# Filler products on TensorE and newly woven step orders in a two-layer audio tower

## The chip, the cores and the metric

The kernel runs on all 8 NeuronCores of one Trainium2 chip, as one program that every core executes on its own data. The metric is the device time of the slowest core in microseconds, and the median of several executions is given. A profile shows one execution on its slowest core; the cores do not talk to each other.

## The reference

The input x holds 32 clips of 375 frames with 64 channels. Cut to what matters:

```python
h = tok(x)                       # 9-tap convolution to 128 channels, scaled by the
                                 # norm of each window, tanh, bias, relu: 367 tokens
h = h + attn0(layernorm(h))      # two 2-layer MLPs (hidden 512) give embs and K|Q,
                                 # A = softmax(Q K'), out = A embs
h = h + ffn0(layernorm(h))       # second layernorm, x_attn = n W' + b + x, then
                                 # fc1 (512) gelu fc2, next, gelu (first expert)
h = h + attn1(layernorm(h))      # 8 heads of 16, softmax, output projection
h = h + ffn1(layernorm(h))       # top-2 of 8 experts, hidden 256, computed densely
```

## The kernel before, in words

Each core computes four of the 32 clips, called batches 0 to 3. A batch goes through three streams of steps: "a" (convolution, attn0, ffn0), "b" (attn1) and "c" (ffn1). Tokens lie in three chunks of 124 (372 columns). Batches 0 and 2 use the buffers of one lane, batches 1 and 3 those of another; a step is named by stream and batch, so that `b1.st3` is the fourth transposed-score step of attn1 of batch 1. A further stream "s" (`s0`) splits weights into a high and a low float32r part and computes two side products: `s0.kb` (L976 to L984, sixteen products with one column each) and `s0.ob` (L986 to L990).

Every engine runs one fixed list of steps, written out in full in `ORDER` (L90 to L207): four lists, for GpSimd, TensorE, ScalarE and VectorE. `weave` takes the next step of a stream in the order of the list, and an engine issues its instructions strictly in that order; waits on semaphores inside a step hold up everything listed after it. SyncE issues the loads at the start in a fixed order (L579 to L592): x of batch 0, the convolution's weights, small weights, x of batch 1, then the weights of the later stages; the stores follow at the end of each batch.

Steps that the text below follows:

- `a.window` on VectorE (`a0.squares`, L516 to L519) or GpSimd (batches 1 to 3) makes running sums of squares; TensorE's `a.window` (L723) turns them with one-column products by `ONE`; VectorE and GpSimd make the scale from it (L1281 to L1287, L608). `ONE` is set by GpSimd at L695, and TensorE's list starts with a wait for it (L1061).
- `a.conv`, `a.conv/1`, `a.conv/2` (L736) are five float32 products 128x124 by 128x128 for each chunk; each float32 product stands as two records in the trace. ScalarE's `a.tanh` (L1073) needs all three chunks and the scale.
- `a.norm1` (L1293, L1294, L1261 to L1268), a GpSimd power (L608) and `a.scale1` (L1301) make the first layernorm; `a.turn1` (L745) transposes it on TensorE; ScalarE makes its high part (L1078), VectorE the low part (L1308).
- `a.hid0` to `a.hid3` and `a.hid0/e` to `a.hid3/e` are three float32r products each (L707 to L709, high by high, low by high, high by low), into three PSUM banks in turn; VectorE leaves a `hid` bank by two operations (L1315, L1318), ScalarE a `hid/e` bank by one (L1087). `a.queries` and `a.keys` (twelve products each) read what VectorE left.
- `a.turn2`, `a.attn`, `a.fc1`, `a.fc2`, `a.last` are ffn0; `b.qk`, `b.s` (scores, whose maxima VectorE takes at L1461), `b.st` (transposed scores, whose exponentials ScalarE takes at L1208), `b.av` (L930), `b.ctx`, `b.ctxT`, `b.proj` are attn1; `c.turn2`, `c.router`, `c.p`, `c.q` (first expert layer), `c.e` (second layer, L1052, accumulated by VectorE at L1551) are ffn1.
- `PC` is a pair of PSUM banks that the "c" stream of batches 0 to 2 uses, and before them the two side products. `k.w2_out` counts VectorE's accumulations in a "c" stream; `c.turn2` of batches 1 and 2 waits for all of the previous batch's.

Of the kernel before, what the change touches and what calls it, by code (L numbers as in the profile page):

```python
# [33 lines left out]
D = 128  # L34
# [18 lines left out]
ET_HEADS = 5  # L53
LANES = 2
# [19 lines left out]
def offsets(parts):  # L74
    at, n = {}, 0
    for name, width in parts:
# [38 lines left out]
        b1.s10 b0.st6/2 b0.st7 b1.s10/1 b0.st7/1 b1.s11 b0.st7/2 b1.s11/1 b0.av1 b1.maxT b0.av1/1 b0.av1/2
        b1.st0 b1.st0/1 b0.ctx b1.st0/2 b1.st1 b1.st1/1 b1.st1/2 b0.ctxT b1.st2 b1.st2/1 b1.st2/2 b0.proj
        b1.st3 b1.st3/1 b1.st3/2 b1.st4 b1.st4/1 b1.st4/2 b1.av0 b1.av0/1 b1.av0/2 b1.st5 b1.st5/1 a2.window
        b1.st5/2 b1.st6 c0.turn2 b1.st6/1 b1.st6/2 a2.conv b1.st7 c0.router a2.conv/1 b1.st7/1 b1.st7/2
        c0.first b1.av1 a2.conv/2 c0.combT b1.av1/1 b1.av1/2 c0.bias b1.ctx c0.p0 c0.e0 c0.e0/1 b1.ctxT
        c0.e0/2 a2.turn1 b1.proj c0.q0 c0.p1 a2.hid0 a2.hid0/e a2.hid1 c0.e1 c0.e1/1 c0.e1/2 a2.hid1/e  # L120
        a2.hid2 a2.hid2/e a2.hid3 a3.window a3.conv a3.conv/1 a3.conv/2 a2.hid3/e a2.queries a2.queries/1
        a2.queries/2 a2.queries/3 a2.keys c0.q1 a2.keys/1 a2.keys/2 a2.keys/3 c0.p2 c0.e2 c0.e2/1 c0.e2/2
        a3.turn1 a2.emb a2.emb/1 a3.hid0 a3.hid0/e a2.emb/2 a3.hid1 a3.hid1/e a3.hid2 a2.scores a3.hid2/e
        a3.hid3 a3.hid3/e a3.queries a3.queries/1 a3.queries/2 a3.queries/3 a3.keys a3.keys/1 a3.keys/2
        a3.keys/3 a3.emb a3.emb/1 a3.emb/2 a2.probsT a3.scores c0.q2 a2.attend a2.attend/1 a2.attend/2
        a3.probsT c0.p3 c0.e3 c0.e3/1 c0.e3/2 a3.attend a3.attend/1 a3.attend/2 c0.q3 c0.p4 c0.e4 a2.turn2
        c0.e4/1 c0.e4/2 c0.q4 a2.attn c0.p5 c0.e5 c0.e5/1 c0.e5/2 a2.fc1_0 c0.q5 a2.fc1_1 c0.p6 c0.e6
        c0.e6/1 c0.e6/2 c0.q6 a3.turn2 a2.fc1_2 c0.e7 c0.e7/1 c0.e7/2 a3.attn a2.fc1_3 a2.fc2 a2.fc2/1
        c1.turn2 a3.fc1_0 a3.fc1_1 c1.router a2.fc2/2 a2.fc2/3 a3.fc1_2 a3.fc1_3 a3.fc2 c1.first a2.last
# [12 lines left out]
        b3.st3 b3.st3/1 b3.st3/2 b2.ctxT b3.st4 b3.st4/1 b3.st4/2 b2.proj b3.av0 b3.av0/1 b3.av0/2 b3.st5
        b3.st5/1 b3.st5/2 b3.st6 c2.turn2 b3.st6/1 b3.st6/2 c2.router b3.st7 b3.st7/1 b3.st7/2 c2.first
# [3 lines left out]
        c3.e0/1 c3.e0/2 c2.e5 c3.q0 c2.e5/1 c3.p1 c3.e1 c3.e1/1 c3.e1/2 c3.q1 c2.e5/2 c2.q5 c3.p2 c3.e2  # L147
# [17 lines left out]
        a2.emb a3.hid1/e a3.hid2/e a3.hid3/e c0.p2 a3.queries a2.exp a3.keys a3.emb a2.probsT a2.probsT/2
# [88 lines left out]
def tower_kernel(nc, x, weights, split_w, cols, rows, ffw, out):  # L254
    with ExitStack() as ctx:
# [1409 lines left out]
```

## Time and profile before

| | us |
|---|---|
| median of 3 executions | 338.09 |
| lowest and highest of the 3 | 337.65, 339.74 |
| the profiled execution | 340.2 |
| its span, first to last instruction, slowest core (5) | 338.4 |
| spans of the 8 cores | 334.2 to 338.4 |
| TensorE busy on core 5 | 306.4 (91%) |

The time of an execution is that of its slowest core, and in the profiled one 1.8 us lie around that core's span. PEclk in the profile is the share of TensorE's full clock that was granted: 1.00 is 2.4 GHz, 0.50 is 1.2 GHz.

### The profile page before, as it was taken

How to read it: one execution, taken by the hardware profiler on the slowest of the kernel's cores; microseconds unless marked ns; L12 is line 12 of the kernel's file. 1: busy time of each engine (PE TensorE's matmuls, PEld its weight loads, DVE VectorE, ACT ScalarE, POOL GpSimd, SP SyncE). 2: the span in 40 equal slices, each digit the busy share in tenths (PEclk: the TensorE clock that was granted, in tenths of full speed). 3: DMA queues.
4: the chain of work that ended last, by engine and by line, in shares of the span. 5: the costliest groups of instructions: out<-in, count | busy, mean ns of one | idle time of the engine just before them, and what ended most of it. 6: DMA issues, size and time to landing. Idle time of an engine off the chain costs nothing.

```text
span 338.4 us, 5406 instructions; the slowest of 8 cores (334.2 to 338.4 us)
## 1 busy us (share of the span) xinstructions
PE 306.4 (91%) x1978; PEld 257.7 (76%) x1978; DVE 217.6 (64%) x657; ACT 173.4 (51%) x355; POOL 73.1 (22%) x122
## 2 busy tenths in 40 slices
PE   1979899879798998999999999999999999989993
PEld 1979798747565555889999898789986455889993
DVE  2266566555999683587674784789999535565433
ACT  0242174645644657833336647677428768365430
POOL 1623251012746205114400110156400000010000
PEclk9976999799999999999999999999999997999998
DMA  6990000000000000000000000000000000000001
GB/s 136 279 310 29 0 2 1 2 0 0 2 2 0 0 2 0 0 2 3 1 0 2 0 2 23 2 0 2 0 3 1 0 2 22 2 0 2 0 3 44
DMA packets 3618, 7.45 MB, mean 22 GB/s; under 512 B 460, under 2 KB 2568, under 8 KB 3336
## 3 DMA queue, kind: packets, MB, share of 16 engines
q1 hardware_dynamic: 3592, 7.11, 7.5%
q8 instruction: 16, 0.26, 0.3%
q14 instruction: 10, 0.08, 0.1%
HBM read 6.35 MB, written 0.75 MB: 21 GB/s over the span
## 4 chain that ended last, share of the span: by engine, by line
PE 67%; DVE 19%; ACT 8%; issue 2%; POOL 1%; DMA 1%; SPq 0%; DVEq 0%; ACTq 0%
PE PC L1052 8%; PE P L707 6%; ACT ET L1208 6%; PE P L709 6%; PE P L708 5%; DVE MX L1461 5%; PE P L930 5%; PE P L736 4%; PE P L948 3%; PE P L1052 3%; PE P L791 3%; PE P L911 3%; PE PC L707 2%; PE P L851 2%; PE P L819 2%
## 5 line engine op out<-in xcount | busy, mean ns | idle before, releaser
L1461 DVE TENSOR_REDUCE MX<-P 124x1 f32<-124x367 f32 x96 | 45.2, 530 | 5.4 <-PE P L911 5.1
L1208 ACT ACTIVATE ET<-P 124x372 f32<-124x372 f32 (+1 forms) x96 | 39.7, 496 | 5.9 <-PE P L948 4.7
L1239 ACT ACTIVATE G<-PC,C 128x372 f32<-128x372 f32 x48 | 26.7, 570 | 26.2 <-PE PC L709 25.9
L1052 PE MATMUL PC<-W,G 128*124 128x128 f32 x288 | 38.1, 275 | 0.9 <-ACT G L1239 0.4
L1052 PEld LDWEIGHTS PC<-W,G 128*124 128x124 f32 x288 | 35.7, 186 | 2.5 <-ACT G L1239 1.5
L948 PE MATMUL P<-Q,KZ 128*124 128x372 f32 (+1 forms) x96 | 32.8, 394 | 2.0 <-ACT ET L1208 0.9
L911 PE MATMUL P<-KZ,Q 128*124 128x372 f32 x96 | 28.9, 364 | 2.2 <-DVE MX L1461 0.9
L608 POOL TENSOR_TENSOR smA<-smA,EXPO 124x3 f32<-124x3 f32 (+1 forms) x12 | 12.2, 1013 | 83.0 <-DVE smA L1359 44.6
L948 PEld LDWEIGHTS P<-Q,KZ 128*124 128x124 f32 (+1 forms) x96 | 16.4, 182 | 14.9 <-ACT ET L1208 6.3
L1182 ACT ACTIVATE QKL<-P,C 128x372 fp32r<-128x372 f32 x32 | 19.7, 662 | 14.8 <-PE P L709 12.7
L1551 DVE SCALAR_TENSOR_TENSOR HC<-PC,CB,HC 124x128 f32<-124x128 f32 x72 | 20.8, 344 | 8.5 <-PE PC L1052 8.3
L608 POOL TENSOR_TENSOR smB<-smB,EXPO 124x3 f32<-124x3 f32 x8 | 6.8, 855 | 85.0 <-DVE smB L1268 85.0
L911 PEld LDWEIGHTS P<-KZ,Q 128*124 128x124 f32 x96 | 16.7, 184 | 8.6 <-DVE MX L1461 6.7
L707 PE MATMUL PC<-XHc,WH 128*128 128x372 f32 x48 | 19.4, 404 | 1.4 <-DVE HC L1551 1.2
L930 PE MATMUL P<-ET,V 124*32 124x372 f32 (+1 forms) x192 | 17.7, 494 | 2.1 <-ACT ET L1208 2.0
L1087 ACT ACTIVATE E1t<-P,C 128x372 f32<-128x372 f32 x16 | 9.0, 572 | 18.2 <-PE P L709 18.2
L685 POOL TENSOR_SCALAR KZ<-QKL,C 128x372 fp32r<-128x372 f32 x32 | 18.1, 578 | 0.0
L736 PE MATMUL P<-W,XX 128*124 128x128 f32 x120 | 17.4, 310 | 0.0
L736 PEld LDWEIGHTS P<-W,XX 128*124 128x124 f32 x120 | 16.6, 220 | 0.6 <-issue 0.6
L709 PE MATMUL PC<-XHc,WL 128*128 128x372 f32 x48 | 16.2, 338 | 0.0
L708 PE MATMUL PC<-XLc,WH 128*128 128x372 f32 x48 | 16.2, 338 | 0.0
L1239 ACT ACTIVATE G<-P,C 128x372 f32<-128x372 f32 x16 | 9.0, 570 | 14.0 <-PE P L709 14.0
(224 smaller groups left out, 721.7 us busy)
## 6 DMA issues: line engine op xcount, KB each, us to landing
WS<-in_split_w SPq DMA_DIRECT2D x1, 1536.0 KB, 15.2
W<-in_weights SPq DMA_DIRECT2D x1, 1280.0 KB, 19.2
WS<-in_split_w SPq DMA_DIRECT2D x2, 512.0 KB, 7.2
XX<-in_x SPq DMA_DIRECT2D x8, 95.5 KB, 6.5
FW<-in_ffw SPq DMA_DIRECT2D x1, 514.5 KB, 11.0
out<-HC SPq DMA_DIRECT2D x4, 124.0 KB
W<-in_weights SPq DMA_DIRECT2D x1, 384.0 KB, 9.7
W<-in_weights SPq DMA_DIRECT2D x1, 320.0 KB, 4.6
```

The lines of the kernel that those rows point to most:

```text
L707: pe.matmul(o, wt[0], xt[0], start=first, stop=False)
L708: pe.matmul(o, wt[0], xt[1], start=False, stop=False)
L709: return pe.matmul(o, wt[1], xt[0], start=False, stop=last)
L736: mm = pe.matmul(tm(1, l.P)[:, c, :], l.XX[:, c * TP + 2 * j:c * TP + 2 * j + TP], w("conv", j), start=(j == 0), stop=(j == NPAIR - 1))
L911: pe.matmul(l.P[0:TP, (1 + u) % 3, 0:NT], chunk(l.Q[:, h // 2, :], c), l.KZ[:, h, :], start=True, stop=True).then_inc(l.s1_mm.sem, 1)
L930: mm = pe.matmul(l.P[32 * j:32 * j + 32, 0, 0:NT], l.V[0:keys(k), k, 4 * q + j, :], l.ET[0:keys(k), (4 * q + j) % ET_HEADS, k, :], start=( ...
L948: pe.matmul(l.P[0:keys(k), st_bank(i), 0:NT], chunk(l.KZ[:, h, :], k, keys(k)), l.Q2[:, h // 2, :], start=True, stop=True).then_inc(l.st_m ...
L1052: mm = pe.matmul(tm((e + 1) % 2, k.PC)[:, c, :], chunk(k.G1[:, (2 * e + j) % 4, :], c), w("w2", 2 * e + j), start=(j == 0), stop=(j == 1))
L1208: s.activation(l.ET[0:rows, h % ET_HEADS, k, :], l.P[0:rows, st_bank(i), 0:NT], ACT.Exp, scale=FACTOR).then_inc(l.exp1.sem, 1)
L1239: s.activation(k.G1[:, t % 4, :], k.PC[:, bank, 0:NT], ACT.Gelu, bias=col("b1", t))\
L1461: v.tensor_reduce(l.MX[:, u // CH, u % CH:u % CH + 1], l.P[0:TP, (1 + u) % 3, 0:L], AX.X, ALU.max)\
L1551: last = v.scalar_tensor_tensor(out=k.HC[:, c, :], in0=tm((e + 1) % 2, k.PC)[:, c, :], scalar=k.CB[:, c, e:e + 1], in1=k.HC[:, c, :], op0= ...
```

## The change

A filler is one float32 product of ones by ones (128x128 by 128 columns, both operands the constant `ONE` read with stride 0) into bank 0 of `PC`; nothing reads its result. Fourteen are issued right after TensorE's first wait (for `ONE`) and ahead of its list. Twelve more are steps `c0.f0` to `c0.f11` of batch 0's "c" stream, six are steps `c2.f0` to `c2.f5` of batch 2's; the first of these six waits for batch 1's last accumulation, as `c2.turn2` did and does. So that fillers do not overwrite `s0.kb`'s result, that result moves to bank 1 of `PC`, and `s0.ob`, which writes bank 1, now waits until it has been read (`sides` at 2).

```diff
+WARM_UP, FILLERS = 14, (12, 0, 6, 0)
...
+            ones = ONE[:, :].to_broadcast([128, D])
+            def filler():
+                pe.matmul(PC[:, 0, 0:D], ones, ones, start=True, stop=True)
...
-                        mm = pe.matmul(PC[:, 0, i:i + 1], WS[:, at:at + D], col("bk1", j), start=(j == 0), stop=(j == 3))
+                        mm = pe.matmul(PC[:, 1, i:i + 1], WS[:, at:at + D], col("bk1", j), start=(j == 0), stop=(j == 3))
...
                 pe.wait_ge(rest_loaded.sem, 16)
+                pe.wait_ge(sides.sem, 2)
...
             def pe_c(b):
                 (l, n), (k, m) = ab_of(b), c_of(b)
+                for i in range(FILLERS[b]):
+                    yield f"c.f{i}"
+                    if i == 0 and m > 0:
+                        pe.wait_ge(k.w2_out.sem, k.w2_out.before(m))
+                    filler()
...
             pe.wait_ge(consts_set.sem, 1)
+            for _ in range(WARM_UP):
+                filler()
...
-                v.tensor_tensor(BK[:, :], PC[:, 0, 0:2], C[:, C_AT["bk2"][0]:C_AT["bk2"][1]], ALU.add)\
+                v.tensor_tensor(BK[:, :], PC[:, 1, 0:2], C[:, C_AT["bk2"][0]:C_AT["bk2"][1]], ALU.add)\
```

All four lists of `ORDER` are new; they hold the same steps as before and the fillers. The parts that the text below speaks of:

```diff
     "gpsimd": """
-        a0.window a0.root b1.presets b0.presets a1.window a0.rstd1 a1.root s0.k2/0 s0.k2/1 a1.rstd1 a1.bias
+        b1.presets a0.window a0.root b0.presets a1.window a0.rstd1 a0.bias s0.k2/0 s0.k2/1 a1.root a1.rstd1
...
     "tensor": """
-        a0.window a0.conv a0.conv/1 a0.conv/2 a1.window a1.conv a1.conv/1 a1.conv/2 a0.turn1 s0.kb a0.hid0
-        a0.hid0/e a0.hid1 a0.hid1/e a0.hid2 a0.hid2/e a0.hid3 a0.hid3/e a0.queries a0.queries/1 a0.queries/2
-        a0.queries/3 a1.turn1 a0.keys a0.keys/1 a0.keys/2 a1.hid0 a1.hid0/e a0.keys/3 a0.emb a1.hid1
+        c0.f0 a0.window a0.conv a0.conv/1 a0.conv/2 a1.window a1.conv a1.conv/1 a0.turn1 a1.conv/2 a0.hid0
+        a0.hid0/e a0.hid1 s0.kb a0.hid1/e a0.hid2 a0.hid2/e a0.hid3 a0.hid3/e a0.queries a0.queries/1
+        a0.queries/2 c0.f1 a0.queries/3 a0.keys a0.keys/1 a0.keys/2 a0.keys/3 a1.turn1 a0.emb a0.emb/1
...
+        a1.emb a0.attend a0.attend/1 a0.attend/2 a1.emb/1 a1.emb/2 a1.scores c0.f2 c0.f3 s0.ob a0.turn2
...
+        a0.fc2/1 a0.fc2/2 a1.turn2 a0.fc2/3 c0.f4 a1.attn a0.last c0.f5 c0.f6 a1.fc1_0 a1.fc1_1 a1.fc1_2
+        a1.fc1_3 a1.fc2 a1.fc2/1 a1.fc2/2 a1.fc2/3 b0.turn1 a1.last c0.f7 b0.qk0 b0.qk0/k b0.qk1 b0.qk1/k
+        b0.qk2 b0.qk2/k b0.qk3 b0.qk3/k c0.f8 b0.values b0.s0 b0.s0/1 b0.s1 b0.s1/1 b1.turn1 b0.s2 b0.s2/1
...
+        b1.qk1/k b0.s8/1 b1.qk2 b0.s9 b0.s9/1 c0.f9 b0.s10 b1.qk2/k b1.qk3 b0.s10/1 b0.s11 b0.s11/1 b1.qk3/k
...
+        b0.st5/2 c0.f10 b0.st6 b1.s8 b0.st6/1 b1.s8/1 b1.s9 b0.st6/2 b0.st7 b1.s9/1 b1.s10 b0.st7/1 b1.s10/1
...
+        b1.st1/1 b1.st1/2 b0.ctxT b1.st2 b1.st2/1 b1.st2/2 b0.proj b1.st3 c0.f11 b1.st3/1 b1.st3/2 b1.st4
...
+        b2.av1/1 b3.st1/2 b3.st2 b2.av1/2 b3.st2/1 b3.st2/2 b2.ctx b3.st3 b3.st3/1 b3.st3/2 c1.e7/2 b3.st4
+        b2.ctxT b3.st4/1 b3.st4/2 c2.f0 b2.proj b3.av0 b3.av0/1 b3.av0/2 b3.st5 b3.st5/1 c2.f1 c2.f2 c2.f3
+        c2.f4 b3.st5/2 b3.st6 c2.f5 c2.turn2 b3.st6/1 b3.st6/2 c2.router b3.st7 b3.st7/1 b3.st7/2 c2.first
...
     "scalar": """
-        a0.tanh s0.k1 a0.turn1 s0.e1 a1.tanh s0.k2 a0.hid0/e a0.hid1/e a0.hid2/e a0.hid3/e a0.queries
+        a0.tanh s0.k1 s0.e1 a0.turn1 s0.k2 a0.hid0/e a0.hid1/e a1.tanh a0.hid2/e a0.hid3/e a0.queries
...
     "vector": """
-        a0.squares a0.window a0.clamp a0.norm1 a0.scale1 s0.hid/0 a1.window a1.clamp a0.turn1 s0.hid/1 s0.kb
-        a0.hid0 a0.hid1 a0.hid2 s0.kb/1 a1.norm1 a0.hid3 a1.scale1 a1.turn1 a1.hid0 a1.hid1 a1.hid2
+        a0.squares a0.window a0.clamp a0.norm1 a1.window a0.scale1 s0.hid/0 s0.hid/1 s0.kb a0.turn1 a0.hid0
+        a0.hid1 s0.kb/1 a1.clamp a0.hid2 a0.hid3 a1.norm1 a1.scale1 a1.turn1 a0.queries a0.keys a1.hid0
...
-        b3.maxT/3 b2.ctx b2.proj b2.norm2 c1.e7 b2.scale2 c2.router c2.x_low c2.top2 c2.rank c2.combT b3.ctx
+        c1.e6 b3.maxT/3 b2.ctx c1.e7 b2.proj b2.norm2 b2.scale2 c2.router c2.x_low c2.top2 c2.rank c2.combT
```

## Rows read from the trace of the kernel before

**Rows 1.** Spans of the cores, with the mean granted TensorE clock of each.

```profile
core 4: 334.2 us, clock 0.985
core 5: 338.4 us, clock 0.970
```

**Rows 2.** Page of core 5: busy time by engine, TensorE's busy tenths in 40 slices.

```profile
PE 306.4 (91%) x1978; PEld 257.7 (76%) x1978; DVE 217.6 (64%) x657; ACT 173.4 (51%) x355; POOL 73.1 (22%) x122
...
PE   1979899879798998999999999999999999989993
```

**Rows 3.** Stretches, core 5: length; busy PE, PEld, DVE, ACT, POOL; PEclk, DMA share, GB/s.

```profile
7.28:14.90 7.62, 7.62 (x36) 7.44 (x36) 2.38 (x4) 0.00 (x0) 5.67 (x11) 1.00 0.98 252
19.20:21.50 2.30, 0.01 (x1) 0.00 (x0) 1.28 (x8) 0.00 (x0) 0.87 (x1) 0.95 0.98 365
21.50:31.30 9.80, 9.74 (x38) 9.73 (x39) 5.39 (x14) 3.97 (x8) 3.41 (x3) 0.50 0.45 135
62.20:65.60 3.40, 3.40 (x15) 2.78 (x15) 2.02 (x5) 2.29 (x4) 0.00 (x0) 0.50 0.00 0
284.10:287.50 3.40, 3.40 (x15) 2.14 (x18) 2.24 (x8) 2.95 (x5) 0.00 (x0) 0.50 0.00 0
```

**Rows 4.** Timeline of core 5, TensorE: start, length, line, operands.

```profile
7.28 1.37 PE L723 MATMUL P<-ONE,E1t 128*124 128x1 f32 x6 [7.28 <-DVE E1t L519]
8.51 6.40 PE L736 MATMUL P<-W,XX 128*124 128x128 f32 x30
15.03 0.81 PE L723 MATMUL P<-ONE,E1t 128*124 128x1 f32 x6
15.70 3.52 PE L736 MATMUL P<-W,XX 128*124 128x128 f32 x30
22.20 3.42 PE L983 MATMUL PC<-C,WS 128*128 128x1 f32 x16
```

**Rows 5.** Timeline of core 5, all engines, up to 36.5 us.

```profile
0.85 0.10 POOL L695 MEMSET ONE<- 128x1 f32 x1
...
10.56 0.40 POOL L666 MEMSET V<- 124x360 f32 x1
...
11.64 0.55 DVE L1287 TENSOR_SCALAR smA<-smA 124x3 f32<-124x3 f32 x1
...
14.01 0.96 POOL L519 TENSOR_TENSOR E1t<-E1t 64x372 f32<-64x372 f32 x1
...
14.99 1.28 ACT L1073 ACT_TABLE_LOAD   x1 [14.99 <-PE P L736]
...
16.28 0.88 ACT L1073 ACTIVATE TOK<-P,smA 124x128 f32<-124x128 f32 x3
...
20.55 0.86 DVE L1301 TENSOR_SCALAR NA<-HA,mvA,smA 124x128 f32<-124x128 f32 x3 [0.98 <-POOL smA L608]
...
23.54 0.55 DVE L1308 TENSOR_TENSOR XLa<-P,XHa 128x372 fp32r<-128x372 f32 x1
...
34.57 0.60 DVE L1318 SCALAR_TENSOR_TENSOR K1L<-P,NBK,K1H 128x372 fp32r<-128x372 f32 x1
...
35.99 0.54 PE L745 MATMUL P<-W,NA 124*128 124x124 f32 x3
```

**Rows 6.** Timeline of core 4, 20 to 34 us.

```profile
21.27 1.85 PE L983 MATMUL PC<-C,WS 128*128 128x1 f32 x16
...
23.70 0.50 PE L707 MATMUL P<-XHa,WH 128*128 128x372 f32 x1 [0.59 <-DVE XLa L1308]
...
32.12 0.61 DVE L1318 SCALAR_TENSOR_TENSOR K1L<-P,NBK,K1H 128x372 fp32r<-128x372 f32 x1
...
33.55 0.54 PE L745 MATMUL P<-W,NA 124*128 124x124 f32 x3
```

**Rows 7.** Timeline of core 5, TensorE, 276 to 289 us.

```profile
277.18 2.08 PE L930 MATMUL P<-ET,V 124*32 124x372 f32 x24 [0.20 <-ACT ET L1208]
...
286.27 2.66 PE L930 MATMUL P<-ET,V 124*32 124x372 f32 x24
```

More of the change, by code:

```diff
@@ L115 @@
[L115 to L129, printed above, removed]
@@ new lines @@
+        b0.st7/2 b1.s11 b1.s11/1 b0.av1 b0.av1/1 b1.maxT b0.av1/2 b1.st0 b1.st0/1 b0.ctx b1.st0/2 b1.st1
+        b1.st1/1 b1.st1/2 b0.ctxT b1.st2 b1.st2/1 b1.st2/2 b0.proj b1.st3 c0.f11 b1.st3/1 b1.st3/2 b1.st4
+        b1.st4/1 b1.st4/2 b1.av0 b1.av0/1 b1.av0/2 b1.st5 b1.st5/1 a2.window b1.st5/2 b1.st6 c0.turn2
+        a2.conv b1.st6/1 c0.router b1.st6/2 b1.st7 a2.conv/1 b1.st7/1 b1.st7/2 c0.first a2.conv/2 b1.av1
+        c0.combT b1.av1/1 b1.av1/2 c0.bias b1.ctx c0.p0 c0.e0 c0.e0/1 c0.e0/2 b1.ctxT a2.turn1 c0.q0 b1.proj
@@ new lines @@
+        c0.p1 c0.e1 a2.hid0 c0.e1/1 c0.e1/2 a2.hid0/e a2.hid1 a2.hid1/e c0.q1 c0.p2 a3.window a3.conv
+        a2.hid2 a2.hid2/e a2.hid3 a3.conv/1 a2.hid3/e a3.conv/2 a2.queries a2.queries/1 a2.queries/2
+        a2.queries/3 a2.keys a2.keys/1 a2.keys/2 c0.e2 c0.e2/1 c0.e2/2 a2.keys/3 a3.turn1 a2.emb a2.emb/1
+        a3.hid0 a2.emb/2 a3.hid0/e a3.hid1 a3.hid1/e a3.hid2 a2.scores a3.hid2/e a3.hid3 a3.hid3/e
+        a3.queries a3.queries/1 a3.queries/2 a3.queries/3 a3.keys a3.keys/1 a3.keys/2 a3.keys/3 a3.emb
@@ L192 @@
-        c0.router c0.x_low c0.top2 c0.rank c0.combT a2.norm1 c0.bias b1.ctx a2.scale1 c0.e0 a2.turn1 b1.proj
-        a2.hid0 a2.hid1 a2.hid2 a2.hid3 a3.window a3.clamp b1.norm2 c0.e1 a3.norm1 a2.queries a3.scale1
-        a3.turn1 a2.keys a3.hid0 a3.hid1 a3.hid2 a2.scores a2.scores/1 a2.scores/2 a3.hid3 a3.queries
-        a3.keys a2.probsT a3.scores a3.scores/1 a3.scores/2 a2.recip c0.e2 a2.attend a2.moments2 a3.probsT
-        a3.recip a2.scale2 a2.scale3 c0.e3 a3.attend a3.moments2 c0.e4 a2.attn c0.e5 a3.scale2 b1.scale2
@@ new lines @@
+        b1.s5/1 b1.s6 b1.s6/1 b1.s7 b1.s7/1 b1.s8 b1.s8/1 b1.s9 b1.s9/1 b1.s10 b1.s10/1 b1.s11 b1.s11/1
+        b1.maxT b1.maxT/0 b1.maxT/1 b1.maxT/2 b1.maxT/3 b0.ctx b0.proj b0.norm2 b0.scale2 a2.window a2.clamp
+        c0.router c0.x_low c0.top2 c0.rank c0.combT a2.norm1 c0.bias b1.ctx a2.scale1 c0.e0 a2.turn1 b1.proj
+        a2.hid0 c0.e1 a2.hid1 a3.window a2.hid2 a2.hid3 a3.clamp a3.norm1 a3.scale1 a3.turn1 a3.hid0
+        a2.queries a2.keys a3.hid1 a3.hid2 c0.e2 a3.hid3 a2.scores a2.scores/1 a2.scores/2 b1.norm2
@@ new lines @@
+        a3.queries a3.keys a2.probsT a3.scores a3.scores/1 a3.scores/2 a2.recip a2.attend a2.moments2
+        a3.probsT c0.e3 a2.scale2 a2.scale3 a3.recip a3.attend a3.moments2 c0.e4 a2.attn c0.e5 a3.scale2
+        a3.scale3 b1.scale2 c0.e6 c0.e7 a3.attn c1.router c1.x_low c1.top2 c1.rank a2.last c1.combT
+        a2.result b2.norm1 c1.bias a3.last b2.scale1 a3.result c1.e0 b3.norm1 b2.turn1 b3.scale1 b2.qk0
+        b2.qk0/k b2.qk1 b3.turn1 b2.qk1/k b2.qk2 c1.e1 b2.qk2/k b2.qk3 b2.qk3/k b2.s0 b2.s0/1 b3.qk0 b2.s1
```

138 lines of the change are left out of this document (65 added, 73 removed).

## The prediction

> **What bounds the kernel now.** I read the spans of the cores first [rows 1]: cores 4 and 5 run the same program and differ by 4.2 us, and the slower one has the lower mean clock, 0.970 against 0.985. The reader is to see that the time of the slowest core is partly a matter of clock. Then the page's busy times and slices [rows 2]: TensorE is busy for 306.4 of 338.4 us, with 9 in nearly every slice behind the first third. So it is the bound, the time lost early is hardly won back later, and its 32.0 idle us lie mostly in the first 120. Then the stretches [rows 3]: on core 5 the granted clock is 0.50 (1.2 GHz) from 21.5 to 31.3, from 62.2 to 65.6 and from 284.1 to 287.5, and 1.00 (2.4 GHz) elsewhere while products run. The first of these follows 2.30 us in which TensorE did nothing. Last the timeline of the start [rows 4]: the convolution of batch 0 and that of batch 1 are the same fifteen products (30 records), yet take 6.40 and 3.52 us; the one-column products ahead of them take 1.37 and 0.81. So the array starts at the low level and reaches the high one only near 14.5 us, although the clock's row reads 1.00 from the beginning. I go by the durations.
>
> The Trainium skill, page "TensorE: Matmul & The Clock Gate", section "What's actually happening", says that the low clock is the default and that activity releases it; its section "Seeing it yourself" warns that the recorded clock events can be unreliable. The trace agrees with both by the pair 6.40 and 3.52 under a recorded 1.00. What the recorded clock alone would make of the change is the second rival.
>
> **The change, step by step, on core 5.**
>
> *A. The fifteen fillers at the start* (fourteen and `c0.f0`). A filler has the shape of a convolution product without its accumulation, so 6.40/15 = 0.427 us at the low clock and 3.52/15 = 0.235 at the high one [rows 4]. `ONE` is ready at 0.95 [rows 5]; fifteen at the low clock end at 0.95 + 6.40 = 7.35, against a first product at 7.28. They lie in idle time; at worst they delay the start by 0.1 us here and some 0.5 on cores that start earlier, less if the clock rises on the way. What is queued behind them is all of TensorE's list. I take 0.
>
> With the array at the high clock from 7.3 on, `a0.window` saves 1.37 - 0.81 = 0.56 and `a0.conv` 6.40 - 3.52 = 2.88; the convolution would end near 11.6 instead of 14.99. The other input of `a0.tanh`, the scale, is ready at 11.64 + 0.55 = 12.19 [rows 5], and 0.56 earlier for the earlier window, 11.63. The two meet, so ScalarE's table load starts at 11.7 instead of 14.99: 3.3 us. The bounds are 0 (the clock does not rise before 14 anyway) and 3.4.
>
> *B. From the layernorm to the keys.* The chain from the table load to `a0.scale1`'s end, 20.55 + 0.86 = 21.41, is ScalarE, VectorE and GpSimd; it keeps its length and ends at 18.1. Meanwhile TensorE is out of work: batch 1's window sums end at 14.01 + 0.96 = 14.97 on GpSimd, of which moving one of two sets of presets away gives back some 0.8 (0.40 for its first fill [rows 5] and about as much for the two others), so 14.2. From 11.6 to 14.2 TensorE idles: a new hole of 2.6 us. `a1.window` and two chunks (0.81 + 2/3 x 3.52 = 3.2) end at 17.4, in time for `a0.turn1` at 18.1; the third chunk fills the wait behind it. The low half of the transposed input ends 24.09 - 21.41 = 2.7 behind `a0.scale1` today [rows 5]; the new list puts both weight splits ahead of it instead of batch 1's clamp, and I keep 2.7: `a0.hid0` starts at 20.8. It starts behind `s0.kb` today, which ends at 25.62, and at 23.70 on core 4, where `s0.kb` takes 1.85 instead of 3.42 [rows 4, 6]. `s0.kb` is now behind `a0.hid1`, in VectorE's shadow.
>
> The hidden stage ends with VectorE's last L1318 at 35.17 on core 5 and 32.73 on core 4 [rows 5, 6], 9.6 and 9.0 behind `hid0`. Eight VectorE operations of 0.6 to 0.62, a first triple of about 0.5 and 0.7 of small steps make 6.2 at the high clock, since `a1.norm1` moves from the middle to the end: 20.8 + 6.2 = 27.0. Batch 1 pays for it: its layernorm now starts there, and the same chain took batch 0 21.41 - 17.16 = 4.2 us from tanh's end (16.28 + 0.88) on. So `a1.turn1` is at 31.2 instead of 35.99. By then the new list has done all twelve products of `a0.keys`, which stand behind it today: 12 x 0.235 x 372/512 = 2.05 (a float32 product passes 128 columns four times). The lead there is 35.99 - 31.2 + 2.05 = 6.9 us on core 5; on core 4, which starts 0.5 earlier, 33.55 - 30.7 + 2.05 = 4.9. I take 6.9; the bounds are 2 (the hole, first rival) and 8.
>
> *C. The low stretch at 62.2.* Its 3.40 us at half speed cost at most 1.7. `c0.f2` to `c0.f6` are placed among the waits ahead of it, five at 0.235 = 1.2, mostly idle time. Net 0.9 gained, between -1.2 and 1.7.
>
> *D. The low stretch at 284.1.* The attend step takes 2.66 in it and 2.08 just before [rows 7], 0.58; six float32r triples' products there lose 6 x 0.17 = 1.0 at most. The six `c2` fillers cost 6 x 0.235 = 1.4 where ScalarE is busy for 2.95 of 3.40 us [rows 3]; half on the path, 0.7. Net 0.7 gained, between -1.4 and 1.6. The wait that comes with `c2.f0` (for batch 1's last accumulation) holds `b2.proj` and `b3.av0` on TensorE; VectorE has that accumulation behind `b2.ctx`, while TensorE still has a transpose and two score products to do. I cost it at nothing; if VectorE is late, it costs about 1 us.
>
> *E. `c0.f1` and `c0.f7` to `c0.f11`*, six at 0.235 = 1.4; most stand where VectorE or ScalarE sets the pace. I take 0.4, between 0 and 1.4. `s0.ob`'s new wait is for a result long read.
>
> *F. All other reorderings.* Of 32.0 idle us, 7.28 lie ahead of the first product and 2.30 in the hole; the rest is 22 us, of which the reordering may win or lose a fifth, 4 us. No row says which; I take 0.
>
> Sum on core 5: 6.9 + 0.9 + 0.7 - 0.4 = 8.1, a span of 330.3; core 4 gains 4.9 + 0.9 - 0.7 - 0.4 = 4.7 and ends at 329.5. The cores meet. With 1.8 around the span the profiled execution of 340.2 becomes 332.1. The median of 338.09 lies 2.1 under that execution, presumably with less time at the low clock; this part is gone afterwards, so I forecast 331.8 for the median, 1.9% less.
>
> **The rivals.** *First: the clock falls in the new hole.* TensorE idles from 11.6 to 14.2 and then issues one-column products; after 2.30 idle us it fell today [rows 3]. Then `a1.conv` runs at half speed ahead of `a0.turn1`: `a1.window` 1.37 and two chunks 4.27 end at 19.8, 1.7 later, and part of the hidden stage is slow too, some 2 us more. Lead 6.9 - 3.7 = 3.2: 335.5. For it: the hole is as long as today's. Against: VectorE, not TensorE, then bounds the hidden stage.
>
> The same page of the Trainium skill, section "HAM oscillation — how this bites in real kernels", says that the slow start is paid again after each burst that ends in a wait. That the fall behind 2.30 idle us repeats this here, the trace agrees.
>
> *Second: the start is already at the full clock*, as the recorded 1.00 says [rows 3]. Then A gives nothing, and 3.3 of the gain go: 335.1. Against it: 6.40 and 3.52 for the same products.
>
> *Third, on the other side: the low stretch is not avoided but begins earlier and lasts.* It is the hole again, with the 9.80 us of 0.50 that core 5 has today [rows 3] now from 14.2 to 24: then both convolution and hidden stage are slow, the lead at `a1.turn1` is gone, and the seventeen fillers behind the start, at 0.235, lie on a full TensorE: 338.1 + 4.0 = 342.1. It decides for slower from the point where the lead is under 4.0. Against it: the third chunk and the hidden triples follow each other closely there, and such work brought the clock back by 31.3 today.
>
> *Fourth: the reordering wins as well*, 4 us of step F: 327.8.
>
> **How the numbers follow.** Forecast 0.55 (own range 329 to 334.5); first rival 0.16, second 0.06, third 0.11, fourth 0.12. A measurement of this kernel can tell about 1% from no change, 334.7 to 341.5. Faster: 0.55 + 0.12 = 0.67 and a little of the first, less what a bad F takes from the forecast: 0.67. Same: most of the first two and of the third: 0.25. Slower: 0.08. The range from 327 to 338.5 leaves out the third rival and the tails.
>
> **What would show it.** Right: L736's first thirty records take about 3.5 us; the table load at 11.7; granted clock 1.00 from 21 to 31 on all cores; `a1.turn1` at 31; spans of all cores within 2 us of each other near 330. Wrong: 0.50 between 14 and 20 (first or third rival), an early lead that is lost by 140 us (F), or fillers behind which ScalarE or VectorE sit idle (C to E).

## The result, and the profile after

The changed kernel takes 329.37 us (median of 4 executions, 329.30 to 330.48). Beside runs of the kernel before on the same chip the ratio of the times is 0.973, with a 95% interval of 0.969 to 0.977: 2.7% faster. In a second measurement it was 0.971 (0.9685 to 0.974). Some executions of any of these kernels run slower, with a lower granted clock on one die; the ratios leave them out, among them three of the four executions of "start only" below (347.5 to 347.8) and three of the five of "no steps" (343.1 to 361.8).

The first view, as [rows 1], is that of the cores in the profiled execution, which took 329.31 us:

```profile
core 0: 325.5 us, clock 0.991
...
core 5: 324.8 us, clock 0.997
...
core 7: 327.3 us, clock 0.980
```

The slowest core is now core 7; core 5, slowest before with 338.4 us, is 13.6 us shorter. The spans still differ by 3.1 us, and the slowest core has again the lowest mean clock. The page of core 7, as [rows 2], with the granted clock by slices below TensorE's busy tenths:

```profile
PE 306.5 (94%) x2042; PEld 262.6 (80%) x2042; DVE 217.2 (66%) x657; ACT 175.2 (54%) x355; POOL 74.1 (23%) x122
...
PE   8799998897988998999999999999999999999993
...
PEclk9879999999997999999999999999999999999998
```

Busy time is what it was, 306.5 against 306.4 us, though 32 fillers (64 more records) are in it; it is idle time and time at the low clock that went. Ahead of the last slice, in which no product is left, the clock's row has two dips, in the second and third slice and in the thirteenth. The timeline of core 7 at the start, against [rows 4, 5] (start, length, engine, line, what; in brackets the idle time ahead and who ended it):

```profile
1.00 6.53 PE L717 MATMUL PC<-ONE 128*128 128x128 f32 x30 [1.00 <-POOL WARM L698]
...
5.61 0.54 DVE L521 TENSOR_TENSOR E1t<-E1t 64x372 f32<-64x372 f32 x1
...
7.37 0.71 PE L731 MATMUL P<-ONE,E1t 128*124 128x1 f32 x6
...
7.94 3.52 PE L744 MATMUL P<-W,XX 128*124 128x128 f32 x30
...
11.53 1.28 ACT L1090 ACT_TABLE_LOAD   x1 [11.53 <-PE P L744]
12.62 0.96 POOL L521 TENSOR_TENSOR E1t<-E1t 64x372 f32<-64x372 f32 x1
...
13.63 1.12 PE L731 MATMUL P<-ONE,E1t 128*124 128x1 f32 x6 [2.17 <-POOL E1t L521]
...
14.61 4.61 PE L744 MATMUL P<-W,XX 128*124 128x128 f32 x20
```

The first line is the fifteen fillers, 0.435 us each: the array is at the low level (on core 5 they take 5.82 us, so there it rises on the way). The fourth is batch 0's convolution, 3.52 us where it was 6.40. The fifth is the table load, at 11.53 where it was 14.99. Then the new hole: TensorE waits 2.17 us for batch 1's window sums, and what follows is slow, twenty records of the next convolution in 4.61 us where 3.52 would do for thirty. The stretches of core 7, as [rows 3] (length; busy PE, PEld, DVE, ACT, POOL; granted clock; DMA share; GB/s):

```profile
1.00:7.40 6.40, 6.39 (x32) 6.40 (x32) 2.28 (x8) 0.00 (x0) 1.50 (x5) 1.00 0.69 151
11.50:13.90 2.40, 0.27 (x3) 0.27 (x3) 0.08 (x1) 2.35 (x5) 1.92 (x3) 1.00 1.00 206
13.97:20.80 6.83, 6.83 (x34) 6.83 (x34) 4.55 (x18) 1.71 (x4) 3.00 (x3) 0.50 1.00 338
20.80:31.00 10.20, 9.87 (x66) 9.57 (x66) 7.49 (x23) 4.04 (x9) 3.82 (x4) 1.00 0.46 142
58.80:62.20 3.40, 3.40 (x21) 3.03 (x20) 2.27 (x12) 2.11 (x4) 0.41 (x1) 1.00 0.00 0
99.30:102.70 3.40, 2.38 (x10) 1.35 (x9) 3.40 (x9) 3.23 (x6) 2.96 (x6) 1.00 0.00 0
102.70:106.10 3.40, 3.40 (x12) 3.40 (x12) 2.34 (x5) 2.78 (x7) 0.36 (x1) 0.50 0.00 0
272.00:279.00 7.00, 6.80 (x51) 4.08 (x50) 3.96 (x14) 5.83 (x13) 0.00 (x0) 1.00 0.01 2
```

The hidden stage from 20.8 on, the work near 60 and that near 275 now run at the full clock. Instead core 7 has 0.50 for 6.83 us behind the hole, and for 3.40 us from 102.7 on, where nothing was slow before. Over the eight cores of this execution the clock falls at the hole on cores 3, 4 and 7, near 102 on cores 0, 1, 2 and 7, and on cores 5 and 6 not at all while products are left. The wait itself does not tell the cores apart: it is 2.06 to 2.31 us on all eight, and 2.17 on core 6 as on core 7. In the second profile of the same kernel it is 2.17 to 3.80, and the clock falls there on five cores. Why it falls behind one such wait and not behind another, these rows do not show.

How far a core has come is read from two operations that every kernel has, VectorE's last step of ffn0 for batches 1 and 3 (`HN`). On core 5 of the kernel before, on core 5 of the changed one and on its core 7 they are, in that order:

```profile
84.13 0.56 DVE L1389 TENSOR_TENSOR HN<-HA,EMB 124x384 f32<-124x384 f32 x1 [0.59 <-ACT EMB L1136]
...
220.69 0.56 DVE L1389 TENSOR_TENSOR HN<-HA,EMB 124x384 f32<-124x384 f32 x1
```

```profile
30.86 0.54 PE L753 MATMUL P<-W,NA 124*128 124x124 f32 x3
...
75.04 0.56 DVE L1406 TENSOR_TENSOR HN<-HA,EMB 124x384 f32<-124x384 f32 x1 [0.59 <-ACT EMB L1153]
...
210.12 0.55 DVE L1406 TENSOR_TENSOR HN<-HA,EMB 124x384 f32<-124x384 f32 x1
...
244.13 0.98 DVE L1490 TENSOR_TENSOR Q<-P,Q 128x372 fp32r<-128x372 f32 x2
```

```profile
32.35 0.54 PE L753 MATMUL P<-W,NA 124*128 124x124 f32 x3
...
76.52 0.56 DVE L1406 TENSOR_TENSOR HN<-HA,EMB 124x384 f32<-124x384 f32 x1 [0.59 <-ACT EMB L1153]
...
212.75 0.55 DVE L1406 TENSOR_TENSOR HN<-HA,EMB 124x384 f32<-124x384 f32 x1
```

Core 5 is 9.1 us ahead at batch 1's `HN`. From there to batch 3's it takes 210.12 - 75.04 = 135.1 us where it took 136.6, 1.5 less, and from there to the end of its span (338.4 and 324.8) 3.0 less. The three parts make the 13.6. Core 7 is 1.48 behind core 5 at the first `HN`, by the hole, and 1.15 more at the second, by the stretch at 102.7: that makes 2.6, its distance to core 5 at the end (2.5). Cores 0, 1 and 2, which have only the second stretch, take 136.2 from `HN` to `HN` like core 7; cores 3, 4 and 6 take 135.0 to 135.1 like core 5. So a fall of 3.40 us at 102 costs 1.15 us on a core.

### The profile page after: what moved, and what is told of

It is laid out like the page before. It is cut to its first block, busy times and chain, and to the rows that moved or that the text cites. A ratio compares the mean times of both kernels' runs of the same rounds, so it can differ in the third digit from the quotient of the medians.

```text
span 327.3 us, 5532 instructions; the slowest of 8 cores (324.2 to 327.3 us)
## 1 busy us (share of the span) xinstructions
PE 306.5 (94%) x2042; PEld 262.6 (80%) x2042; DVE 217.2 (66%) x657; ACT 175.2 (54%) x355; POOL 74.1 (23%) x122
## 4 chain that ended last, share of the span: by engine, by line
PE 72%; DVE 14%; ACT 7%; POOL 3%; issue 2%; DVEq 0%; POOLq 0%
PE PC L1067 9%; PE P L956 6%; PE P L709 6%; PE P L711 5%; PE P L710 5%; PE P L938 5%; PE P L744 4%; PE P L919 4%; DVE MX L1478 3%; PE P L1067 3%; PE P L799 3%; PE PC L717 3%; PE PC L709 2%; ACT ET L1225 2%; PE PC L711 2%; PE PC L710 2%
## 5 line engine op out<-in xcount | busy, mean ns | idle before, releaser
L919 PE MATMUL P<-KZ,Q 128*124 128x372 f32 x96 | 31.8, 376 | 1.6 <-DVE Q L1460 0.6
L956 PEld LDWEIGHTS P<-Q,KZ 128*124 128x124 f32 (+1 forms) x96 | 17.3, 192 | 13.1 <-ACT ET L1225 7.2
L919 PEld LDWEIGHTS P<-KZ,Q 128*124 128x124 f32 x96 | 17.9, 192 | 7.7 <-DVE MX L1478 5.1
L709 PE MATMUL PC<-XHc,WH 128*128 128x372 f32 x48 | 18.6, 388 | 1.1 <-DVE HC L1568 0.9
L1568 DVE SCALAR_TENSOR_TENSOR HC<-P,CB,HC 124x128 f32<-124x128 f32 x24 | 6.9, 345 | 14.6 <-PE P L1067 14.6
```

The lines of the kernel that those rows point to most:

```text
L919: pe.matmul(l.P[0:TP, (1 + u) % 3, 0:NT], chunk(l.Q[:, h // 2, :], c), l.KZ[:, h, :], start=True, stop=True).then_inc(l.s1_mm.sem, 1)
L956: pe.matmul(l.P[0:keys(k), st_bank(i), 0:NT], chunk(l.KZ[:, h, :], k, keys(k)), l.Q2[:, h // 2, :], start=True, stop=True).then_inc(l.st_m ...
L1568: last = v.scalar_tensor_tensor(out=k.HC[:, c, :], in0=tm((e + 1) % 2, k.PC)[:, c, :], scalar=k.CB[:, c, e:e + 1], in1=k.HC[:, c, :], op0= ...
```

## The experiments

The theory was that of the prediction: the fourteen products at the start bring the high clock, the reordering of the first 30 us uses it, and the eighteen filler steps keep the clock up later. The rivals were that the orders do most of it, and that the hole behind the first convolution gives part of the start back.

**Orders without any filler, start without orders, start without steps, steps without start.** The first takes the fillers out of the changed kernel, the second puts the fourteen into the old one, the others remove one half of the fillers.

```diff
-WARM_UP, FILLERS = 14, (12, 0, 6, 0)
+WARM_UP, FILLERS = 0, (0, 0, 0, 0)     # orders only
+WARM_UP, FILLERS = 14, (0, 0, 0, 0)    # no steps
+WARM_UP, FILLERS = 0, (12, 0, 6, 0)    # no start
...
+            for _ in range(14):            # in the old kernel: start only
+                filler()
```

> The new orders without any filler (none at the start, none as steps). If the gain of 8.7 us is shared, as the prediction has it (3.3 from the convolution at the high clock, the rest from the order of the hidden stage and from later stretches), about 333 to 335: L744's first thirty records take 6.4 us again, the table load is back near 15. If the orders alone make the gain and the fillers are along for the ride: 329 to 330. If the fillers make all of it: 337 to 338.

Orders only: ratio 0.981 (0.979 to 0.984), profiled spans of 328.0 to 331.9. So the orders alone give 1.9%. The prediction gave them 3.6 of the 6.9 us in step B (what is left when A's 3.3 are taken off) and 0 in step F; the rival is right in kind. Core 0, whose clock does not fall anywhere, needs 328.0 with its slow start. On seven of eight cores the clock falls between 274 and 277.

> The kernel before with the fourteen fillers at the start alone, its orders unchanged. If the gain is shared: about 334 to 335, with the first convolution at 3.5 us and the table load near 11.7, and the clock still falling in the wait ahead of the hidden stage. If the fillers at the start make the gain: 329 to 330. If they do nothing (start already at the full clock): 338.

Start only: one execution can be compared, 337.07 against 339.38 to 340.69 for the kernel before beside it, which is no ratio. The trace of core 5 tells more:

```profile
6.94 3.52 PE L743 MATMUL P<-W,XX 128*124 128x128 f32 x30
...
10.72 1.28 ACT L1082 ACT_TABLE_LOAD   x1 [10.72 <-DVE smA L1296]
...
13.46 0.81 PE L730 MATMUL P<-ONE,E1t 128*124 128x1 f32 x6 [3.00 <-POOL E1t L520]
```

The start works in the old orders too, even earlier (10.72). But then TensorE waits 3.00 us, and on every core of that execution the clock falls between 12.7 and 16, near 57 on seven cores and near 279 on seven. Core 5, which has the first fall alone, needs 329.6 us; the seven others 333.2 to 335.1. The two later falls explain the distance: from `a1.turn1` to batch 1's `HN` the seven need 48.1 us where core 5 needs 46.6, and from batch 3's `HN` to the end 117.3 to 118.0 where it needs 116.2. They take back a good part of what the start had won.

> The changed kernel with its fourteen fillers at the start and none of the eighteen that are steps. If the steps are worth what the prediction gave them (0.9 and 0.7 gained, 0.4 lost): 330 to 331, with stretches at the low clock near 55 to 62 and 270 to 285 on some cores. If the steps only cost TensorE time: 328 or less. If they carry the gain: 333 or more.

No steps: 0.975 (0.9715 to 0.9785), spans of 326.1 to 329.7. Against orders only the start is worth 0.6 points, 2.1 us. Without steps the clock falls near 272 on seven of eight cores, for example on core 4 (the stretch ahead of the fall, and the slow one):

```profile
268.50:271.95 3.45, 3.19 (x16) 2.13 (x16) 1.07 (x6) 3.26 (x10) 0.00 (x0) 1.00 0.00 0
271.95:275.36 3.41, 3.41 (x18) 1.95 (x21) 2.38 (x9) 2.76 (x4) 0.00 (x0) 0.50 0.00 0
```

Near 58 it does not fall on any core although `c0.f2` to `c0.f6` are gone; in "orders only" it falls there on two (1 and 3).

> The changed kernel without the fourteen fillers at the start; its eighteen steps stay (one of them stands first in the list). If the start is worth 3.3 us: 332 to 333. If it is worth nothing, or is paid back by the hole between the two convolutions: 329.5.

No start: 0.977 (0.974 to 0.979), and no fall later than 22 on any core. Cores 0, 1 and 4 have none at all and need 326.6 to 327.5; cores 5 and 6 of the changed kernel, with the fast start and no fall, need 324.8 and 324.2. So the start is worth some 2 to 3 us where no fall intervenes.

**Late or early steps in the old order.** The four lists were put together anew: once with the changed order ahead of batch 2's attn1 and `c1`, and the old one from there on; once the other way round. The fillers are in both.

```diff
 ORDER: steps ahead of b2.turn1 / c1.q0 as in the changed kernel
-       steps from there on, changed order
+       steps from there on, order before                # late old
...
-       steps ahead of c1, changed order
+       steps ahead of c1, order before                  # early old
```

> The changed kernel with the steps of batches 2 and 3's attn1 and batches 1 to 3's ffn1 put back into the order before, on all four engines (the other steps and the fillers stay, the first c2 filler moved two steps back). Theory: half of what the orders are worth at equal clock lies in batch 2's score stage, where the changed kernel gains 2.2 us between batch 3's ffn0 result and batch 2's last maxT step (34.4 instead of 36.7 us) although the clock is high in both: this kernel needs 36.7 there again and ends 2 to 3 us later than the changed one, 331.5 to 332.5 if that has 329.4. Rival: the orders are worth something only in the first 40 us: no change here, 329.4.

Late old: 0.978 (0.974 to 0.982). Core 0 has no fall, so it can be laid beside core 5 of the changed kernel:

```profile
209.55 0.56 DVE L1405 TENSOR_TENSOR HN<-HA,EMB 124x384 f32<-124x384 f32 x1
...
246.26 0.54 DVE L1489 TENSOR_TENSOR Q<-P,Q 128x372 fp32r<-128x372 f32 x1
```

From batch 3's `HN` to the last of batch 2's maxima (`Q`, written by `b2.maxT`) it takes 246.80 - 210.11 = 36.7 us; core 5 of the changed kernel takes 245.11 - 210.67 = 34.4. To the end of the span it is 116.1 against 114.1. So the late order gives 2.0 us at the end, and wins them in the score stage of batch 2. A likely reason is VectorE's list there, though TensorE's and ScalarE's differ too: the new one has four steps of batch 3's score maxima ahead of `b2.maxT` where the old one has seven, nine instead of eleven ahead of the last part of `b2.maxT`, and `c1.e6`, which stood between the two, comes behind `b3.maxT/2`. Whether it is one of these moves, and which, was not tried. In this kernel the clock falls near 276 on two cores although the six `c2` fillers are in it.

> The complement: the steps of the first four streams (convolution, attn0, ffn0, attn1 of batches 0 and 1, ffn1 of batch 0, weight splits) in the order before, later ones and fillers as changed. Theory: the early orders are worth about 2 to 3 us (hidden stage, batch 0's score stage): 331.5 to 333. Rival (the early orders carry the gain, as step B has it with 3.6 of 6.9 us): 333 or more. Rival (the late ones alone): 329.5 to 330.

Early old: 0.985 (0.982 to 0.988), the highest ratio of all. That is 333.0 on the scale of the forecast, where 331.5 to 333 was expected and 333 or more if the early orders carry the gain; the two can't be told apart by it. Core 5 has no fall:

```profile
76.55 0.56 DVE L1405 TENSOR_TENSOR HN<-HA,EMB 124x384 f32<-124x384 f32 x1 [0.59 <-ACT EMB L1152]
...
213.12 0.55 DVE L1405 TENSOR_TENSOR HN<-HA,EMB 124x384 f32<-124x384 f32 x1
...
247.11 0.98 DVE L1489 TENSOR_TENSOR Q<-P,Q 128x372 fp32r<-128x372 f32 x2
```

It is 1.5 us later at batch 1's `HN` than core 5 of the changed kernel, needs 136.6 to batch 3's, as the kernel before did, and then 34.4 to the last `Q`, as the changed one does. All seven other cores have a fall between 56 and 59 and need 330.1 to 332.1 us where core 5 needs 327.7. So the early order is worth 3.0 us at equal clock, and it is the order more than the fillers in it that keeps the clock up near 58: with the fillers in the old order it falls there on seven cores, without them in the new order on none ("no steps"), two ("orders only") or one (below).

**No fillers between batches 0 and 1.** `c0.f1` to `c0.f11` are taken out, `c0.f0` at the start stays.

```diff
-WARM_UP, FILLERS = 14, (12, 0, 6, 0)
+WARM_UP, FILLERS = 14, (1, 0, 6, 0)
```

> The changed kernel without c0.f1 to c0.f11 (c0.f0, the fourteen at the start and the six c2 steps stay). Theory: the orders alone already keep the clock up near 57 us on most cores, and the eleven lie in idle time: no difference, 329 to 330, and no stretch at the low clock at 270 to 285. If they cost time on TensorE (1.4 us by step E): 328. If they keep the clock up: 331, with a stretch at 0.50 near 57 on most cores.

0.968 (0.965 to 0.972): with them it was, on another chip, 0.971 (0.9685 to 0.974), and the intervals overlap. The eleven steps neither cost nor give anything that can be measured. Apart from the first 21 us the clock falls on two cores, at 53.5 and at 100.9.

**The hole.** Eight more fillers are put behind `a0.conv/2`, ahead of the wait for batch 1's window sums.

```diff
-WARM_UP, FILLERS = 14, (12, 0, 6, 0)
+WARM_UP, FILLERS = 14, (20, 0, 6, 0)
...
-        c0.f0 a0.window a0.conv a0.conv/1 a0.conv/2 a1.window
+        c0.f0 a0.window a0.conv a0.conv/1 a0.conv/2 c0.f1 c0.f2 c0.f3 c0.f4 c0.f5 c0.f6 c0.f7 c0.f8 a1.window
```

> The changed kernel with eight more fillers right behind a0.conv/2, in the hole of 2.2 us in front of a1.window (8 x 0.235 = 1.9 us). If the hole is what makes the clock fall on cores 3, 4 and 7 (13.97 to 20.8 on core 7, which is 3 us slower than core 6): no stretch at 0.50 between 13 and 21 on any core, and the slowest core ends 1 to 2 us earlier, 327.5 to 328.5. If the clock falls for another reason: it falls still, 329.4. If the fillers run over into a1.window: up to 1 us later on the cores where the clock did not fall.

0.9705 (0.968 to 0.973), no change in the ratio. But the spans of the profiled execution show what it did: 324.3 to 325.5 on seven cores, none with a fall before 21, and 328.4 on core 4 alone. There (timeline):

```profile
11.79 1.95 PE L716 MATMUL PC<-ONE 128*128 128x128 f32 x16
...
12.52 0.82 POOL L517 TENSOR_TENSOR E1t<-XX 128x382 f32<-128x382 f32 x1 [2.74 <-DMA XX<-in_x]
...
16.63 0.81 PE L730 MATMUL P<-ONE,E1t 128*124 128x1 f32 x6 [2.89 <-POOL E1t L520]
```

GpSimd starts batch 1's window sums at 12.52 because x of batch 1 has only just landed; on core 3 it starts at 9.41. Behind the fillers TensorE again waits 2.89 us, and the clock falls at 17.95. So the hole is set by a load as well, whose landing differs from core to core, and the slowest core is the one with the late load.

**Fewer fillers at the start.** The fourteen and `c0.f0` end at 7.53 on core 7, 1.4 us behind the window sums (5.61 + 0.54 = 6.15), so eleven were tried, beside the changed kernel itself in a longer measurement.

```diff
-WARM_UP, FILLERS = 14, (12, 0, 6, 0)
+WARM_UP, FILLERS = 11, (12, 0, 6, 0)
```

> Eleven fillers at the start instead of fourteen. On core 7 of the changed kernel the fillers ran until 7.53, while the sums for a0.window were there at 6.14: 1.2 us lost. If that loss decides, and the clock rises as early with eleven: up to 1 us faster than the changed kernel, 328.5. If the clock needs the three last fillers to be up at the first convolution on some cores: that convolution takes 5 to 6.4 us there and the kernel is 1 to 3 us slower. If the time of the slowest core is set elsewhere (the hole): no difference.

> The changed kernel itself once more, as the measure for the two beside it: ratio 0.973 to the kernel before, within the interval of the first measurement.

Eleven: 0.974 (0.971 to 0.977), fourteen on the same chip 0.971 (0.9685 to 0.974). Not better by these intervals. On seven cores of the profiled execution the first convolution still takes 3.52 us; on core 7, the slowest, it does not (timeline, then stretches):

```profile
1.00 4.33 PE L717 MATMUL PC<-ONE 128*128 128x128 f32 x24 [1.00 <-POOL WARM L698]
...
7.44 1.40 PE L731 MATMUL P<-ONE,E1t 128*124 128x1 f32 x6 [2.11 <-DVE E1t L521]
```

```profile
5.40:7.34 1.94, 0.00 (x0) 0.00 (x0) 1.84 (x4) 0.00 (x0) 0.00 (x0) 1.00 0.98 226
7.34:14.10 6.76, 6.66 (x31) 6.67 (x32) 1.67 (x5) 0.00 (x0) 4.75 (x8) 0.50 0.96 309
```

The fillers end at 5.33, x lands late, TensorE waits 2.11 us, and window products and convolution then run at 0.50. What the fillers had bought is gone before the first product that needs it. The same measurement's profile of the changed kernel has as its slowest core, with 328.4 us, one whose `a1.window` comes at 15.69, behind 3.80 idle us, with 0.50 for 6.83 us from 15.13 on: the hole sets the slowest core there too.

The Trainium skill, page "TensorE: Matmul & The Clock Gate", section "HAM oscillation — how this bites in real kernels", says that bursts of products which are short against the wait behind them pay the slow clock anew each time, and advises work without such waits. The rows agree in part: the clock falls behind 2.11, 2.17 and 3.80 idle us on the cores named, but behind 2.17 us on core 6 of the first profile it does not. Filling the wait with products serves the same end here.

**Hole filled, and x of batch 1 earlier.** SyncE issues the load of batch 1's x right behind the convolution's weights, ahead of three small loads.

```diff
             load_x(0)
             sp.dma_start(W[:, 0:W_CONV], ...)
+            load_x(1)
             sp.dma_start(W[:, W_CONV:W_FIRST], ...)
             sp.dma_start(C[:, :], cols)
             sp.dma_start(ROW[:, :], rows)
-            load_x(1)
```

> The eight fillers in the hole, and SyncE issues x of batch 1 three loads earlier. With the hole filled the clock stayed up on seven cores, but on core 4 a1.window waited until 16.6 for batch 1's x (7.9 us to land, 4.9 on the fastest core), so the clock fell there after all, and that core was 3 to 4 us slower than the others. If the late landing is the cause of the slow core: a1.window starts by 14 on every core, no stretch at 0.50 ahead of 21, all spans within 325.5, and the kernel is 1.5 to 2.5 us faster than the changed one. If the loads only change places and the first layernorm's constants land late instead: a0.norm1 waits and nothing is gained.

0.964 (0.962 to 0.967), median 327.07, where the changed kernel on the same chip is at 0.971 (0.9685 to 0.974). The two intervals do not overlap. The cores, then core 3's start:

```profile
core 3: 324.7 us, clock 0.999
core 4: 324.4 us, clock 0.998
...
core 7: 324.5 us, clock 0.997
```

```profile
7.72 3.52 PE L743 MATMUL P<-W,XX 128*124 128x128 f32 x30
...
11.07 1.95 PE L716 MATMUL PC<-ONE 128*128 128x128 f32 x16
11.31 1.28 ACT L1089 ACT_TABLE_LOAD   x1 [11.31 <-PE P L743]
...
13.40 0.81 PE L730 MATMUL P<-ONE,E1t 128*124 128x1 f32 x6 [0.38 <-POOL E1t L520]
```

The wait for the window sums is 0.38 us, the products behind it are fast (0.81), and no core's clock falls while there is work. All eight spans lie between 324.4 and 324.7: no core got faster than the best ones of the changed kernel, the slow ones came down to them. In the five executions the slowest span is 324.7 to 325.7. The earlier load without the eight fillers was not run. It would hardly do alone: on core 7 of the changed kernel GpSimd goes into batch 1's sums at 9.94 without waiting for the load, and the hole is 2.17 us all the same.

**The six late fillers.** The last kernel takes `c2.f0` to `c2.f5` and their wait out of the one just described.

```diff
-WARM_UP, FILLERS = 14, (20, 0, 6, 0)
+WARM_UP, FILLERS = 14, (20, 0, 0, 0)
```

> The version with the filled hole and the early x of batch 1, without the six c2 fillers (and without the wait that came with the first of them). In the other kernels without fillers as steps the clock fell near 272 to 277 on nearly every core. Step D gave the six 0.7 us net (1.4 saved, 0.7 paid). If they are worth that: the clock falls near 272 for 3.4 us on most cores and the ratio to the kernel before is 0.002 to 0.004 above the 0.964 of the version with them. If the fall costs nothing, as ScalarE sets the pace there: the same ratio, 0.964. If the six cost more than they save: 0.962 or less.

0.971 (0.967 to 0.975), median 329.39, on another chip; the two intervals just touch. The clock falls near 272 on six cores, which need 325.4 to 326.1; the two without a fall need 324.6 and 324.8, as with the fillers. From batch 3's `HN` to the end the six need 115.5 to 116.1 us and the two 114.5. So the six fillers cost nothing that can be seen and save 1.0 to 1.6 us on a core. The ratio moved by 0.007, some 2.4 us, which is more: in four of the six executions the slowest core needs 327.4 to 329.0, and of these no trace is kept.

## Why the prediction came out as it did

The forecast was 331.8 for the median, inside a range of 327.0 to 338.5; 329.37 was measured. The direction and two main steps were right; that the total is 2.4 off is partly two errors against each other: core 5 gained 5.5 us more than the sum said, and the slowest core was another, 2.5 us behind core 5.

*A held.* The convolution takes 3.52 us as predicted, and the table load starts at 11.28 on core 5 and at 11.53 on core 7 (11.7). The price of "some 0.5" at worst on cores that start earlier was too low: on core 7 the fillers hold the first window product until 7.37, 1.2 us after its input is ready at 6.15. The second rival, that the start is already at full clock, fell: under a recorded 1.00 the fillers take 6.53/15 = 0.435 us.

*B held* on cores without a fall: `a1.turn1` comes at 30.86 on core 5 (31.2), which with the 2.05 for the keys is a lead of 7.2 (6.9), and against core 4's 33.55 one of 4.7 (4.9). That it fits so closely is partly luck, for the steps on the way miss in both directions:

```profile
19.77 0.41 PE L709 MATMUL P<-XHa,WH 128*128 128x372 f32 x1 [0.32 <-DVE XLa L1325]
...
26.18 0.60 DVE L1335 SCALAR_TENSOR_TENSOR K1L<-P,NBK,K1H 128x372 fp32r<-128x372 f32 x1
```

`a0.hid0` starts 1.0 us earlier than the 20.8 of the sum, and the hidden stage takes 26.78 - 19.77 = 7.0 us instead of 6.2; its end, 26.8, is then the 27.0 of the sum. The hole came where predicted, from 11.5 to 13.6 on core 7, where it lowers the clock: there `a1.turn1` is at 32.35 and the lead 5.7. That is the first rival's mechanism. It happened on three of eight cores, cost core 7 1.5 us instead of the 3.7 worked out, and with the fall near 102 (1.15) set the metric, which goes by the slowest core. The step that failed is "the cores meet": they did not, by 3.1 us, and that is what the eight fillers and the earlier load mend.

*C was undersized and put down to the wrong part.* Core 5 gains 9.1 - 7.2 = 1.9 more by batch 1's `HN` (0.9 predicted). Core 7 of the kernel before, whose clock stays up there, needs 46.65 us from `a1.turn1` (35.07) to that `HN` (81.72), core 5 needed 48.14: so the fall had cost 1.5, and the other 0.4 is the order's. And it is mainly the early order that keeps the clock up, not `c0.f2` to `c0.f6`: without the steps it falls there on two cores at most, with them in the old order on seven.

*D*: the gain is 1.0 to 1.6 us on a core that would fall, where 1.4 less 0.7 for the fillers was predicted; in the new order the 0.7 was not paid, and the wait of `c2.f0` costs nothing, as predicted. *E*, 0.4, is nothing measurable.

*F, costed at 0, is the mis-sized term.* On core 5 the steps from batch 1's `HN` to batch 3's take 1.5 us less, all of it lost again with the early steps in the old order; the late order gives 2.0 more by the run that puts it back. That is 3.5 us, close to the 4 of the fourth rival. Of the 3.0 us that core 5 gains behind batch 3's `HN`, that leaves 1.0 for D. Core 4 of the kernel before has no fall near 284 and divides them otherwise:

```profile
218.09 0.55 DVE L1389 TENSOR_TENSOR HN<-HA,EMB 124x384 f32<-124x384 f32 x1
```

From there to its end it needs 334.2 - 218.1 = 116.1, core 5 needed 117.7 and needs 114.7 in the changed kernel: 1.6 for the fall and 1.4 for the order. So F is 2.9 to 3.5 us, and the 13.6 are 9.1 + 1.5 + 3.0. The 2.0 was measured with the `c2` fillers in the old order, where they may have cost what they do not cost in the new one. The bound of a fifth of the idle time was a fair one; taking its middle without a look at VectorE's list ahead of `b2.maxT` was not. The third rival, slower, did not come: where the low stretch came earlier, it lasted 3.4 or 6.8 us and not 9.8.

What the forecast did not have at all is the fall near 102 on four cores, 1.15 us each. It comes behind a stretch in which VectorE is busy for 3.40 of 3.40 us around `b0.maxT` and TensorE for 2.38. The same stretch on core 5 (98.0 to 101.4: VectorE 3.40, TensorE 2.41) is not followed by a fall. It is not a fixed trait of this kernel either: the second profile of the same kernel has it on one core of eight, and so have the kernels without steps, without `c0` steps and with the early order put back; the others have it on none. Why, is open.

## What to carry to other kernels

Fillers at the start paid 2 to 3 us, but the work they speed up leaves a wait behind it, and a wait of some 2 us there lost the clock again on some of the cores: follow the speed-up to the next wait, fill that one too, and pull in the load that sets it. When the metric is the slowest core, look at why the cores differ before looking for the mean: here 0.7 points lay in a hole and in the load that lengthens it on one core. And do not cost a newly woven order at nothing: compare, for the engine that sets the pace, which steps of other batches stand ahead of the one that everything waits for.

## What the hardware showed that was not expected

TensorE's busy time is a poor sign of what keeps its clock up. Ahead of the fall at 272 it is shown busy for 3.19 of 3.45 us, in sixteen records, while ScalarE is busy for 3.26; the six `c2` fillers, just ahead of that stretch and in it, are enough to hold the clock in the new order. On core 5 of the changed kernel, at the same place, the two stretches are:

```profile
268.00:271.40 3.40, 3.40 (x21) 2.48 (x19) 1.26 (x7) 2.93 (x8) 0.00 (x0) 1.00 0.00 0
271.40:275.00 3.60, 3.41 (x32) 1.84 (x31) 2.86 (x10) 3.50 (x7) 0.00 (x0) 1.00 0.03 5
```

The Trainium skill, page "TensorE: Matmul & The Clock Gate", section "A second HAM failure mode: psum-queue depth-cycling", tells of a kernel whose products stand still so often and briefly between groups that the clock swings, without one long wait. The fall behind 3.19 busy of 3.45 us agrees in that no long wait stands ahead of it; it is one fall, not a swing.

A fall costs less than half of its length here: 3.40 us at half speed cost 1.5 us near 62 and 1.15 us at 102, and at the hole nearly nothing on cores 3 and 4, whose batch 1 reaches `HN` 0.1 to 0.4 us behind core 5's, against 1.5 for the 6.83 us on core 7.
